# Weight rows selected by three wide instructions and transposed by DMA instead of TensorE

### What is the reference?

```python
# x: (2, 1024, 2048), ctx: (2, 2048, 2048)
x = x + tanh(g_xattn) * matmul(fake_quant(layernorm(x)), fake_quant(ctx))   # 8 bits, scale and zero point given
# w[o, i] = lut4[o, code[o, i]]; the 4-bit code of a weight lies in four bit planes
# layernorm(x) rows are short enough that the 4-bit weights are always taken
x = x + tanh(g_ffn) * (layernorm(x) @ w.T + bias)
```

### What was edited?

All eight leaves get two buffers, used by even and odd units in turn. A unit's three levels of selection become three predicated copies, over 4096, 2048 and 1024 columns, with the mask broadcast; the first waits for all eight leaves. For units 0 to 13 ScalarE rounds the selected row to float16 (the high row), GpSimd subtracts that from the float32 row (the low row), and SyncE issues two DMA transposes of 128x1024 float16 straight into the weight buffer; units 14 and 15 keep the way through TensorE. From unit 8 on ScalarE makes four leaves of a unit (three of unit 7). The weight buffers hold four output tiles and are reused, so units 8 on wait for the matmuls of earlier ones. The orders of work on all engines follow.

```diff
...
-SELECTS = LEAVES - 1
+SELECTS = 3
...
-ROWS_AFTER = {(5, 3): (0, 1), (5, 4): (2, 3), (6, 5): (4, 5), (6, 6): (6, 7)}
+ROWS_AFTER = {(6, 2): (0, 1), (6, 3): (2, 3), (7, 2): (4, 5, 6, 7)}
 Y_BANKS = 2
-AHEAD = 3
+SETS = 2
...
+BY_DMA = range(0, UNITS - 2)
+FILL_AFTER = {26: 14, 28: 15}
+SUBTRACT_AFTER = {27: 14}
...
-EARLY = 12
-Y_AFTER = {6: 0, 7: 1, 9: 2, 10: 3, 12: 4, 13: 5}
+Y_AFTER = {7: 0, 8: 1, 9: 2, 10: 3, 11: 4, 13: 5}
...
-LEAF_ORDER = ((0, 0), (1, 1), (3, 2), (2, 3), (5, 4), (7, 5), (6, 6), (4, 7))
+POOL_ORDER = (1, 3, 5, 7, 2, 0, 6, 4)
+FREED = {1: 1, 3: 1, 5: 1, 7: 1, 2: 2, 6: 2, 4: 3}
...
 def act_leaves(n):
 
-    return (0, 3) if n >= 9 else (0,) if n == 0 else ()
+    return (2, 4, 6, 0) if n >= 8 else (2, 4, 0) if n == 7 else (0,) if n == 0 else ()
 
 
 def pool_leaves(n):
-    return [i for i, _ in LEAF_ORDER if i not in act_leaves(n)]
+    return [i for i in POOL_ORDER if i not in act_leaves(n)]
+
+
+def low_after(n):
+
+    return 2 if n == 7 else 3
...
-        wT_lower = sb("wT_lower", [P, OT // 2, KT, 2, P], F16)
-
-        leaf = sb("leaf", [P, LEAVES, UI], F32)
-        leaf0 = sb("leaf0", [P, AHEAD - 1, UI], F32)
+        wT_even = sb("wT_even", [P, 2, KT, 2, P], F16)
+        first_split = wT_even[:, 1, KT // 2:].rearrange("p k e m -> p (k e m)").rearrange("p (e n) -> p e n", e=2)
+
+        leaf = sb("leaf", [P, SETS, LEAVES, UI], F32)
+        split = sb("split", [P, 2, 2, UI], F16)
...
+        def rows_of(n, e):
+
+            return first_split[:, e] if n == 0 else split[:, (n - 1) % 2, e]
 
         def wT(o):
-            return wT_lower[:, o] if o < OT // 2 else wT_upper[:, o - OT // 2]
+            return wT_even[:, o % 2] if o // 2 % 2 == 0 else wT_odd[:, o % 2]
...
+            def turn(n):
+
+                sp.wait_ge(row_hi, n + 1)
+                sp.wait_ge(row_lo, n + 1)
+                if n == 3:
+                    sp.wait_ge(w_in[0], 32)
+                if 4 <= n < 8:
+                    sp.wait_ge(a_done, nth(2, 3))
+                if n >= 8:
+                    sp.wait_ge(f_done, (n - 8) // 2 + 1)
+                for e in range(2):
+                    sp.dma_start_transpose(w_blocks(n, slice(0, 8), e), rows_of(n, e)).then_inc(w_in[n], 16)
+
+            for n in BY_DMA:
+                if n in (2, 7):
+                    g = 2 if n == 2 else 3
+                    sp.wait_ge(masks_made, 4 * (g - 1))
+                    sp.wait_ge(b0_ready, g - 1)
+                    load_planes(g)
+                turn(n)
+                if n - 1 in Y_AFTER:
+                    store(Y_AFTER[n - 1])
+            for o in range(Y_AFTER[LAST - 2], OT):
+                store(o)
...
-                freed = dict(LEAF_ORDER)[i]
-                if i == 0:
-                    if n >= AHEAD:
-                        pool.wait_ge(w_full, 4 * (n - AHEAD) + 4)
-                elif n:
-                    pool.wait_ge(selected, SELECTS * (n - 1) + freed)
-                G.tensor_scalar(leaf[:, i] if i else first_leaf(n), b0_bytes(n), lutd[:, n // 2, i:i + 1],
+                if n >= SETS and i == 0:
+                    pool.wait_ge(row_hi, n - SETS + 1)
+                    pool.wait_ge(row_lo, n - SETS + 1)
+                elif n >= SETS:
+                    pool.wait_ge(selected, SELECTS * (n - SETS) + FREED[i])
+                G.tensor_scalar(leaf_of(n, i), b0_bytes(n), lutd[:, n // 2, i:i + 1],
                                 lut[:, n // 2, 2 * i:2 * i + 1], ALU.mult, ALU.add).then_inc(pool_leaf_made, 1)
 
             def leaves(n):
                 pool.wait_ge(b0_ready, n // 4 + 1)
                 for a, i in enumerate(pool_leaves(n)):
                     leaf_made(n, i)
-                    if (n, a) == (1, 0):
-                        scale(NT - 1)
+                    if a == low_after(n) and n >= SETS:
+                        low_row(n - SETS)
+                        if n - 3 in Y_AFTER:
+                            out_add(Y_AFTER[n - 3])
...
+            def low_row(n):
+
+                pool.wait_ge(row_hi, n + 1)
+                if n - 2 in BY_DMA and n > 2:
+                    pool.wait_ge(w_in[n - 2], 32)
+                G.tensor_tensor(rows_of(n, 1), leaf_of(n, 0), rows_of(n, 0), ALU.subtract).then_inc(row_lo, 1)
...
+            leaves(1)
+            scale(NT - 1)
+            for n in range(2, UNITS):
...
+            def high_row(n):
+
+                act.wait_ge(selected, SELECTS * (n + 1))
+                if n > 2:
+                    act.wait_ge(w_in[n - 2], 32)
+                A.activation(rows_of(n, 0), leaf_of(n, 0), ACT.Copy).then_inc(row_hi, 1)
...
             def unit_step(n):
-                if 2 * PAIRED < n <= EARLY:
-                    w_low(n - 1)
-                w_high(n)
-                if n >= EARLY:
+                if n in BY_DMA:
+                    high_row(n)
+                else:
+                    w_high(n)
                     w_low(n)
-                leaves(n + 2)
+                leaves(n + 2, slice(0, 3))
                 for o in X1_OUT_AFTER.get(n, ()):
                     x1_copy(o)
                 if n in Y_AFTER:
                     y_scale(Y_AFTER[n])
+                leaves(n + 2, slice(3, 4))
...
+            high_row(1)
             ctx_scale(2, 0)
             ctx_scale(2, 1)
-            w_high(1)
             ctx_scale(2, 2)
-            w_low(1)
+            high_row(2)
             ctx_scale(2, 3)
             ctx_scale(3, 0)
             ctx_scale(3, 1)
             x1_square(0, 0)
             ctx_scale(3, 2)
+            high_row(3)
+            ctx_scale(3, 3)
             x1_square(1, 0)
-            ctx_scale(3, 3)
-            w_high(2)
             x1_square(0, 1)
             x1_square(1, 1)
-            w_low(2)
             root(4, slice(0, 2))
-            w_high(3)
+            high_row(4)
...
+            def tree(n, part, before):
+                L = leaf[:, n % SETS]
+
+                def made(*leaves):
+                    for i in leaves:
+                        if i in act_leaves(n):
+                            dve.wait_ge(act_leaf_made, act_made(n, i))
+                        else:
+                            dve.wait_ge(pool_leaf_made, pool_made(n, i))
+
+                def choose(dst, src, bit, part=part):
+
+                    mask = mk_bytes[:, bit - 1:bit, part].broadcast_to([P, len(range(8)[dst]), part.stop - part.start])
+                    V.copy_predicated(L[:, dst, part], mask, L[:, src, part]).then_inc(selected, 1)
+
+                made(*range(LEAVES))
+                choose(slice(0, 8, 2), slice(1, 8, 2), 1)
                 yield
-                choose(2, 1, 3, fresh=(2, 3))
+                dve.wait_ge(selected, before + 1)
+                choose(slice(0, 8, 4), slice(2, 8, 4), 2)
                 yield
-                choose(0, 2, 2, results=2)
-                yield
-                choose(4, 1, 5, fresh=(4, 5))
-                yield
-                choose(6, 1, 7, fresh=(6, 7))
-                yield
-                choose(4, 2, 6, results=5)
-                yield
+                dve.wait_ge(selected, before + 2)
                 if n == LAST and part.start:
                     middle = (part.start + part.stop) // 2
-                    choose(0, 3, 4, results=6, part=slice(part.start, middle))
-                    choose(0, 3, 4, results=6, part=slice(middle, part.stop))
+                    choose(slice(0, 1), slice(4, 5), 3, part=slice(part.start, middle))
+                    choose(slice(0, 1), slice(4, 5), 3, part=slice(middle, part.stop))
                 else:
-                    choose(0, 3, 4, results=6)
+                    choose(slice(0, 1), slice(4, 5), 3)
...
-            some(12)
+            some(6)
             x1_chunk(0)
-            some(5)
+            some(2)
...
-                pe.wait_ge(w_out, 4 * n + 4)
+                pe.wait_ge(w_in[n], 32)
...
-            w_fill(0)
             x1_piece(1, 0, p0)
             x1_piece(1, 1, p0)
-            w_subtract(0)
...
```

More of the change, by code:

```diff
@@ L50 @@
 LAST_PARTS = (slice(0, 4), slice(4, 6), slice(6, 8))
-LAST_SELECTS = {4: 0, 6: SELECTS, 8: SELECTS + 1}
+LAST_SELECTS = {4: SELECTS, 6: 2 * SELECTS, 8: 2 * SELECTS + 1}
 EPS = 1e-5
@@ L65 @@
 QUAD = 32
-FILL_AFTER = {8: 8, 12: 9, 15: 10, 18: 11, 22: 12, 24: 13, 26: 14, 28: 15}
-SUBTRACT_AFTER = {half + 1: m for half, m in FILL_AFTER.items() if m != UNITS - 1}
+BY_DMA = range(0, UNITS - 2)
+FILL_AFTER = {26: 14, 28: 15}
+SUBTRACT_AFTER = {27: 14}
 SQUARES = tuple((t, part) for pair in PAIRS for part in range(2) for t in pair)
@@ L73, with through_pe @@
 X1_OUT_AFTER = {8: (6, 7)}
-EARLY = 12
-Y_AFTER = {6: 0, 7: 1, 9: 2, 10: 3, 12: 4, 13: 5}
+Y_AFTER = {7: 0, 8: 1, 9: 2, 10: 3, 11: 4, 13: 5}
 NSCALE = 1024.0
 BITS = 0x01010101
-LEAF_ORDER = ((0, 0), (1, 1), (3, 2), (2, 3), (5, 4), (7, 5), (6, 6), (4, 7))
+POOL_ORDER = (1, 3, 5, 7, 2, 0, 6, 4)
+FREED = {1: 1, 3: 1, 5: 1, 7: 1, 2: 2, 6: 2, 4: 3}
 def act_leaves(n):
```

(137 more changed lines are left out.)

15 lines of the change are left out of this document (removed).

### What does the profiler show before the change?

One profiled execution on the slowest core, in us unless ns is written; L12 is line 12 of the kernel. 1 busy time (PEld: TensorE's weight loads), 2 busy tenths in 40 slices (PEclk: granted clock), 3 DMA queues, 4 the chain that ended last, 5 costly groups with the idle time before them and its releaser, 6 DMA issues.

```text
span 230.1 us, 3205 instructions; the slowest of 8 cores (226.8 to 230.1 us)
## 1 busy us (share of the span) xinstructions
PE 195.2 (85%) x1122; PEld 112.7 (49%) x1122; DVE 201.6 (88%) x314; ACT 137.3 (60%) x136; POOL 162.1 (70%) x149
## 2 busy tenths in 40 slices
PE   0004979999999999987997599999999999599994
PEld 0003546454444545655894489745554545145441
DVE  3998899689998999969889999999999999797921
ACT  8438696997886935776338558453627422537230
POOL 8593099946766884699599997993979777684000
PEclk9999999999999999997999999999999999799999
DMA  4999989899999200000000101010010100000011
GB/s 70 320 336 328 340 264 286 253 249 306 336 346 290 87 4 0 3 0 3 0 3 0 45 0 48 0 46 4 0 46 0 48 0 0 12 35 29 20 46 46
DMA packets 13507, 24.45 MB, mean 106 GB/s; under 512 B 2736, under 2 KB 3760, under 8 KB 12976
## 3 DMA queue, kind: packets, MB, share of 16 engines
q1 hardware_dynamic: 13488, 24.19, 33.4%
HBM read 22.09 MB, written 2.10 MB: 105 GB/s over the span
## 4 chain that ended last, share of the span: by engine, by line
PE 39%; DVE 28%; POOL 13%; issue 11%; DMA 3%; ACT 3%; SPq 1%; DVEq 0%; POOLq 0%; ACTq 0%
PE acc L983 23%; DVE leaf L729 18%; POOL leaf L343 11%; DVE st L764 4%; DMA xs<-x 3%; PE acc L1015 3%; PE acc L1017 3%; PE acc L1016 3%; PE tp L907 3%; DVE mk L708 2%; POOL q_area L377 2%; PE tp L914 1%; PE acc L981 1%; ACT leaf L423 1%; ACT area L465 1%
## 5 line engine op out<-in xcount | busy, mean ns | idle before, releaser
L343 POOL TENSOR_SCALAR leaf<-b,lutd,lut 128x1024 f32<-128x1024 uint8 x113 | 133.9, 1195 | 27.9 <-DVE leaf L729 24.7
L729 DVE COPY_PREDICATED leaf<-mk,leaf 128x1024 f32<-128x1024 uint8 (+2 forms) x120 | 143.2, 1236 | 5.7 <-ACT leaf L423 2.8
L983 PE MATMUL acc<-area,q_area 128*128 128x512 f16 x256 | 61.9, 387 | 0.6 <-ACT area L465 0.5
L983 PEld LDWEIGHTS acc<-area,q_area 128*128 128x128 f16 x256 | 25.2, 99 | 29.9 <-issue 1.7
L465 ACT ACTIVATE area<-area,par,der 128x2048 uint8<-128x2048 f32 x16 | 33.2, 2090 | 3.5 <-DMA area<-ctx 3.5
L481 ACT ACTIVATE area<-tp 128x1024 f16<-128x1024 f32 (+2 forms) x10 | 8.5, 853 | 34.0 <-PE tp L907 34.0
L1015 PE MATMUL acc<-area 128*128 128x512 f16 x64 | 25.0, 390 | 2.7 <-ACT q_area L503 2.7
L1016 PE MATMUL acc<-area 128*128 128x512 f16 x64 | 24.8, 387 | 0.0
L1017 PE MATMUL acc<-area 128*128 128x512 f16 x64 | 24.8, 387 | 0.0
L423 ACT ACTIVATE leaf<-b,lut,lutd 128x1024 f32<-128x1024 uint8 x15 | 17.8, 1231 | 2.8 <-DVE b L695 2.8
L995 PE MATMUL acc<-area,wT_lower 128*128 128x256 f16 x64 | 18.2, 285 | 1.2 <-ACT area L515 1.2
(11 more groups left out here) (119 smaller groups left out, 255.6 us busy)
## 6 DMA issues: line engine op xcount, KB each, us to landing
area<-ctx SPq DMA_DIRECT2D x16, 1024.0 KB, 10.4
xs<-x SPq DMA_DIRECT2D x4, 1024.0 KB, 13.1
out<-q_area SPq DMA_DIRECT2D x8, 256.0 KB, 2.2
qw<-planes SPq DMA_DIRECT2D x4, 256.0 KB, 6.1
lut<-lut SPq DMA_DIRECT2D x1, 64.0 KB, 3.7
par<-par SPq DMA_DIRECT2D x1, 3.0 KB, 3.0
bia<-bias SPq DMA_DIRECT2D x1, 4.0 KB, 14.5
```

Of the source, the lines that this page charges most:

```text
L343: G.tensor_scalar(leaf[:, i] if i else first_leaf(n), b0_bytes(n), lutd[:, n // 2, i:i + 1], lut[:, n // 2, 2 * i:2 * i + 1], ALU.mult, AL ...
L729: V.copy_predicated(L[dst][:, part], mk_bytes[:, bit - 1, part], L[src][:, part]).then_inc(selected, 1)
L983: last = T.matmul(bank(c, t), q1T[:, t, k], q2[:, c % 2, k], start=k == 0, stop=k == KT - 1)
```

### How long did it take before?

| | |
|---|---|
| measured time, median of 3 runs | 231.83 us (231.73 to 232.62) |
| span of the profiled execution, slowest core | 230.1 us |
| PE busy | 195.2 us (85%), 1122 instructions |
| DVE busy | 201.6 us (88%), 314 instructions |
| ACT busy | 137.3 us (60%), 136 instructions |
| POOL busy | 162.1 us (70%), 149 instructions |
| chain that ended last | PE 39%, DVE 28%, POOL 13%, issue 11% of the span |

### Faster or slower?

Run time went up by 2.9%.

The changed kernel takes 239.32 us (median of 5 runs) against 232.04 for the kernel before on the same chip; the ratio is 1.029 with a 95% interval of 1.020 to 1.039.

The account below looks back on a forecast made before the run. The prediction took the making of the sixteen weight units, not matmuls, to bound the kernel where the change acts. It summed 231.8 minus 4, minus 1 to 2 from the early part, to 226.5 us, range 217 to 237.

Parts of the forecast that it names:

- strongest way to the other side: Transposes over 10 us a unit would hold split rows, leaf 0 and VectorE: about 240 us; chance of slower 0.25.
- Wide selects save about 0.5 us a unit, units take 9.55 us.: On VectorE, four fewer select instructions a unit save 0.5 us; units 8 to 15 take about 9.55 us each, not 10.07.
- The 4 us forecast for units 8 to 15: The stretch of units 8 to 15 on VectorE gains some 4 us from the wider selects.
- GpSimd's subtraction takes 2.4 us.: On GpSimd (POOL), subtracting the low row costs 2.4 us for each of fourteen units, 34 us in all.
- The transposes take 4 to 6 us a unit.: A unit's two DMA transposes move as much as two stores, 2.2 us each to landing; estimated 4 to 6 us.
- Unit 3's high row waits for unit 1's transpose, and unit 8 starts near 134 us again.: Early units: that wait holds POOL in unit 5 until about 88 us; unit 8 starts near 134, or up to 10 sooner.
- The sum's 1 to 2 us for this part: The forecast's gain from the early part, before unit 8: 1 to 2 us off the total.
- From unit 8 on nothing but VectorE binds, because GpSimd's 8.5 us of work fit into 9.55.: From unit 8, POOL's 4 leaves, subtraction and add take 8.5 us a unit, below VectorE's 9.55.
- TensorE loses its transposes, which is mostly slack.: TensorE drops the float32 transposes and subtractions of fourteen units; this was taken as mostly slack.

### Why was the prediction wrong?

The prediction was 226.5 us, faster; the kernel took 239.3, slower. That is close to the 240 us that the prediction gave to its strongest way to the other side, but for another reason, so this nearness is luck.

**The main cause is ScalarE's program order in units 6 to 10.** The change gave ScalarE the high rows and four of eight leaves of the late units, and set them in its program behind copies that wait for TensorE. ScalarE works through its program in order: leaf 0 of unit 10, for which GpSimd's subtraction was done at 153.2, was made at 162.82, behind a pair of copies of x1 that stood 6.77 us waiting for TensorE and have nothing to do with it. VectorE, the engine that sets the pace, stood idle 3.82, 1.20 and 4.18 us ahead of units 8, 9 and 10. With only the order of those ScalarE instructions changed, the same computation took 231.4 us instead of 239.3, the time before the change, and the waits ahead of units 9 and 10 were gone. About 5 us of that show on the cores at the ordinary TensorE clock; the rest went with cores held at a lower clock (below). With the DMA transposes replaced by plain copies and the order left, the waits were 9.5 us in all and the time 236.3.

Point by point:

- *Wide selects save about 0.5 us a unit, units take 9.55 us.* Nearly right: 9.64 us against 9.99 before, once VectorE no longer waited. A select of 4096 columns took 4.80 us. The 4 us forecast for units 8 to 15 did not come: from unit 8's mask to unit 15's the slowest core took 5.2 us more than before.
- *GpSimd's subtraction takes 2.4 us.* It took 2.14.
- *The transposes take 4 to 6 us a unit.* From SyncE's first issue to the landing of the second, unit 13's took 4.7 us (205.51 to 210.16). The mechanism named for the other side, transposes of over 10 us a unit, came only for unit 0, behind the context pieces (8.4 us from an issue to its landing), not in the units where VectorE waited.
- *Unit 3's high row waits for unit 1's transpose, and unit 8 starts near 134 us again.* The wait was 4.65 us, and unit 8's mask started at 133.3 on the slowest core, 130.1 to 133.0 on the others, against 134.4 to 134.9 before. The sum's 1 to 2 us for this part came in, on the slowest core 1.2.
- *From unit 8 on nothing but VectorE binds, because GpSimd's 8.5 us of work fit into 9.55.* This step failed. It compared one engine's busy time with the period and left ScalarE out: the sum has no term for ScalarE's high rows and leaves in these units. GpSimd was idle 24.7 us over the whole kernel, waiting for high rows, 17.8 of it for those of units 6 to 9, and VectorE waited for leaf 0, which waits for GpSimd's subtraction in turn. In place of no wait there were 9.2 us.
- *TensorE loses its transposes, which is mostly slack.* This failed too, by a smaller amount: the sum has no term for the end, and there the short way through TensorE was missed. From unit 15's mask to the end of the last output add it took 18.2 to 20.1 us by core before and 20.4 to 20.6 after, on the cores at the ordinary clock. With ScalarE's order mended, a unit sent through ScalarE, GpSimd, the queue and the DMA reached TensorE 8.5 us after its last select; on the slowest core TensorE had then been idle for 4.88 us and ran at half its full clock, and the work on the last two units stands behind it. This ate the 2.5 us by which VectorE came to unit 15 earlier (ratio to before 0.999). With unit 13 put back on TensorE as well the kernel took 228.2 us, ratio 0.983. Most of the 2 us that this won in the last stretch goes with the low clock: one core on which unit 13 came as late, but TensorE kept its full clock, took 1.6 us less there.

Cores held at a low clock made it worse. In the profiled execution two cores stood at a granted clock of 0.75 to 0.81 from 140 us on, and the slowest core at the ordinary clock ended 3.1 us ahead of the slowest of these (233.4 against 236.5). Their waits ahead of units 8 to 10 were no longer, 9.2 and 8.7 us against about 9.5 on five of the other six cores; longer was the stretch behind unit 15's mask, 22.5 and 23.9 us against 20.4 to 20.6. Why cores get that clock was not found out: none had it with ScalarE's order mended alone, in four executions, but with unit 13 put back as well one execution of four had it.

### What carries over to other kernels?

When work moves to an engine, read the place in its program, not only its busy share: what stands ahead of the moved instruction, what that waits for, and whether the pacing engine hangs on it. Put instructions that free or fill the pacing engine's buffers ahead of those that wait for a third engine. A longer path with more throughput suits the middle of a pipeline; in this kernel the last units, behind which no other work covers the delay, were better off on the short one.

### What did the hardware show that was not expected?

A DMA transpose of 128x1024 float16 within SBUF landed 3.2 to 3.3 us after its issue, and a plain copy of the same 256 KB in its place 3.4 to 3.8. The Trainium skill, "Advanced Engine Details and Errata", section "X-Bar Transpose (TRN2)", says that transposing DMAs on this chip are as fast as regular ones; these landing times agree.

In the kernel with ScalarE's order mended, after 4.88 us of idle time, TensorE's first twelve matmuls of 512 columns came every 0.43 us, the 1.2 GHz level, and the following ones, from 209.76 on, every 0.22, the 2.4 GHz level. The drop did not come every time: on one core, in the run in which GpSimd made more of unit 8's leaves, the same matmuls came every 0.22 us straight after 3.13 us of idle time.

And a pair of cores can be held at 0.81 or less for close to a hundred microseconds (from 140 us to the end at 236.5) while the other two cores of its die have means of 0.955 and 0.963.
